# Attention of four images interleaved with the routing of the four before; running averages first; projections by four images; scores in four row groups

## The edit

Attention and routing become one block, with every loop unrolled. In the steps of the four images of quad t, routing of quad t-1 is placed in pieces behind each image, and its last pieces in quad t+1. All averages are made in the steps of quad 0 or before. Keys, queries and values are made for four images at once. The scores of an image are four matmuls, each with 32 of the 128 rows (two heads); the key spread is over two heads. The largest score is subtracted inside the exponential of ScalarE, head by head (eight instructions), instead of by GpSimd. The output bias goes in by a matmul of one row. The row copy and the move into 108 partitions are made quad by quad. Tiles of attention lie in the memory of the experts' weights, so four of the eight parts of the second weights are fetched at the end of attention, and others in between.

```diff
+# TensorE
+            def keys(f):
+                pe.wait_ge(q["xT_ok"], f + 1)
+                pe.matmul(F, wide[:, D:2 * D], xT, start=True, stop=True).then_inc(q["k_done"], 1)
...
             def scores(i):
+                f, b = i // QUAD, i % QUAD
...
+                if i >= 1:
+                    pe.wait_ge(q["s_masked"], i)
+                for g in range(PAIRS):
+                    at_g = slice(2 * DK * g, 2 * DK * g + 2 * DK)
+                    if g >= 2:
+                        pe.wait_ge(q[f"s_first{g % 2}"], i + 1)
+                    pe.matmul(ps_s[0:N, g % 2, 2 * N * (g // 2):2 * N * (g // 2) + 2 * N],
+                              qT[f % 2][at_g, N * b:N * b + N], kx[f % 2][at_g, :, N * b:N * b + N],
+                              start=(g < 2), stop=(g >= 2), skip_group_check=True
+                              ).then_inc(q[f"s_first{g}" if g < 2 else "s_done"], 1)
...
+            for t in range(QUADS):
+                i, s = QUAD * t, t - 1
+                turn_probs(i + 1)
+                if t >= 2:
+                    ranks(s - 1)
+                    turn_gates(s - 1)
+                turn_o(i)
+                scores(i + 3)
+                project_out(i)
...
+                weigh(i + 1)
+                if t >= 2:
+                    second_bias(s - 1)
+                if t == 0:
+                    cema(4)
+                    cema(5)
...
+# ScalarE
+            def exponent(i):
+                act.wait_ge(q["s_max"], i + 1)
+                for h in range(HEADS):
+                    nc.scalar.activation(prob[i % 2][:, h, :], prob[i % 2][:, h, :], ACT.Exp, bias=low[i % 2][:, h:h + 1],
+                                         scale=-1.0).then_inc(q["p_ok" if h == HEADS - 1 else "p_part"], 1)
...
+# VectorE: one quad; routing in pieces behind the images
+            for t in range(QUADS):
+                i, s = QUAD * t, t - 1
+                normalise(i)
+                mask_scores(i + 2)
+                minima(i + 2)
+                accumulate(i)
...
+                if t >= 2:
+                    route_slots(s - 1)
...
+                i = QUAD * t + 1
...
+                if t >= 2:
+                    route_rest(s - 1)
+                if t >= 1:
+                    statistics(s)
...
+                i = QUAD * t + 2
...
+                if t + 2 < QUADS:
+                    spread_keys(t + 2)
+                if t >= 1:
+                    route_tops(s)
...
+                i = QUAD * t + 3
...
+                if t >= 1:
+                    route_gates(s)
+            for s in range(QUADS - 2, QUADS):
+                if s == QUADS - 1:
+                    statistics(s)
+                    route_tops(s)
+                    route_gates(s)
+                route_slots(s)
+                route_rest(s)
...
+# DMA queue
+            def retile(t):
+                sp.wait_ge(q["r_ok"], QUAD * t + QUAD)
+                sp.dma_start(h1_dram[QUAD * t:QUAD * t + QUAD].rearrange("b n d -> n b d"),
+                             r[:, QUAD * t:QUAD * t + QUAD, :]).then_inc(q["h1_out"], 16)
+                sp.wait_ge(q["h1_out"], 16 * t + 16)
...
+                sp.dma_start(rr(t), mine_t.rearrange("(p c) d -> p c d", c=COLS)).then_inc(q["rr_in"], 16)
...
+            retile(7)
+            for g in range(LATE_W2, GROUPS):
+                fetch_w2(sp, g)
```

More of the change, by code:

```diff
@@ L1060, in shifts @@
                                    op0=ALU.mult, op1=ALU.mult).then_inc(q["shift_ok"], 1)
+HEADS, DK = 8, 16
+HALF = HEADS // 2
+PAIRS = HEADS // 2
+HEAD_AT = [0, 1, 4, 5, 2, 3, 6, 7]
+CHUNK = 16
+CHUNKS = D // CHUNK
+NDIM = 16
+UNROLL = 8
+MINE = 20
+KPAD = 2 * N - 1
 GROUPS, EXPERTS = 8, 8
@@ new lines, in attend_and_route @@
+        EARLY_W1 = -(-RUN * (CHUNKS + 1) // (EXPERTS * HID))
+        LATE_W2 = GROUPS - 4
+        late = LATE_W2 * EXPERTS * HID
+        xn = carve(w2_sb, late + 2 * EXPERTS * HID, N, [B, D])
+        prob = [carve(w2_sb, late + HEADS * N * k, N, [HEADS, N]) for k in range(2)]
+        probT = carve(w2_sb, late + HEADS * N * 2, N, [HEADS, N])
+        kx = [carve(w2_sb, late + HEADS * N * (3 + k), D, [2, QUAD * N]) for k in range(2)]
+        xT = carve(w2_sb, late + HEADS * N * 5, D, [QUAD * N])
@@ new lines, in attend_and_route @@
+        on = [carve(w2_sb, late + HEADS * N * 5 + QUAD * N + D * k, N, [D]) for k in range(2)]
+        oT = [carve(w2_sb, late + HEADS * N * 5 + QUAD * N + 2 * D + N * k, D, [N]) for k in range(2)]
+        r = r_home[0:N, :, :]
+        ident = sb("ident_c", [PART, PART])
+        bias = sb("bias", [N, D])
+        ones_row = sb("ones_row", [1, N])
+        mask = sb("mask", [N, N])
+        pair_of = sb("pair_of", [D, 2])
+        head_of = sb("head_of", [D, PAIRS, 2])
+        st = sb("st", [N, B, 6])
@@ new lines, in attend_and_route @@
+        mean = sb("mean", [N, B])
+        gap = sb("gap", [N, B])
+        rstd = sb("rstd_c", [N, B])
+        half = sb("half_c", [PART, B])
+        shift = sb("shift_c", [N, B])
+        halves = ((0, B // 2), (B // 2, B))
+        qT = [sb(f"qT{k}", [D, QUAD * N]) for k in range(2)]
+        vx = [sb(f"vx{k}", [N, QUAD, HEADS, DK + 1]) for k in range(2)]
+        low = [sb(f"low{k}", [N, HEADS]) for k in range(2)]
+        inv = [sb(f"inv{k}", [N, HEADS]) for k in range(2)]
+        blank = sb("blank", [PART, SLOT])
@@ L1120, in route @@
-        xT = [sb(f"xT_d{k}", [D, COLS * ROWS]) for k in range(2)]
+        st_d = sb("st_d", [ROWS, COLS, 6])
+        mv_d = sb("mv_d", [ROWS, COLS, 2])
+        below_d = sb("below_d", [ROWS, COLS])
+        rstd_d = sb("rstd_d", [ROWS, WIDE])
+        shift_d = sb("shift_d", [ROWS, WIDE])
+        xn_d = sb("xn_d", [ROWS, COLS, D])
+        rows = [sb(f"rows{k}", [ROWS, COLS, PICKS, SLOT]) for k in range(ROW_TILES)]
+        xT_d = sb("xT_d", [D, COLS * ROWS])
         place = sb("place", [ROWS, WIDE, PICKS])
@@ L1139, in route @@
         share = sb("share", [ROWS, 2, 2, COLS, GROUPS])
-        gates = [sb(f"gates{k}", [ROWS, COLS, GE]) for k in range(2)]
-        gates_T = [sb(f"gates_T{k}", [GE, COLS * ROWS]) for k in range(2)]
+        gates = sb("gates", [ROWS, COLS, GE])
+        gates_T = sb("gates_T", [GE, COLS * ROWS])
         slot_row = sb("slot_row", [ROWS, COLS, GE])
@@ L1177, in route @@
-        q = {n: sem("d_" + n) for n in names}
+        ps_s = bank("ps_s", 2)
+        ps_p = bank("ps_p", 2)
+        ps_f, ps_o, ps_l, ps_g = bank("ps_f"), bank("ps_o"), bank("ps_l"), bank("ps_g")
+        S = ps_s[0:N, :, 0:HALF * N].rearrange("p a (h j) -> p a h j", h=HALF)
+        F = ps_f[:, 0, 0:QUAD * N]
+        V = ps_f[0:N, 0, :]
+        O = ps_o[0:N, 0, 0:HEADS * (DK + 1)].rearrange("p (h d) -> p h d", h=HEADS)
+        OT = ps_o[:, 0, 160:160 + N]
+        W = ps_o[0:N, 0, 256:256 + D]
@@ new lines, in _ @@
+            for (lo, hi), name in zip(halves, ("h_in", "h_rest")):
+                sp.dma_start(r_home[0:PATCHES, lo:hi, :], h_dram[lo:hi].rearrange("b n d -> n b d")).then_inc(q[name], 16)
+                sp.dma_start(r_home[PATCHES:N, lo:hi, :], txt[lo:hi].rearrange("b n d -> n b d")).then_inc(q[name], 16)
+            for c in range(CHUNKS):
+                start = response[c * CHUNK:c * CHUNK + 1, 0:1]
+                if c >= 2:
+                    sp.wait_ge(q[f"hankel_in{c % 2}"], 16 * (c // 2))
+                sp.dma_start(hankel[c], bass.AP(start.tensor, start.offset, [[1, N], [KPAD, CHUNK], [1, N]])
+                             ).then_inc(q[f"hankel_in{c % 2}"], 16)
@@ new lines, in _ @@
+            sp.wait_ge(q["cema_added"], CHUNKS)
+            retile(0)
+            fetch_w2(sp, 0)
+            fetch_w2(sp, 1)
+            retile(1)
+            fetch_w2(sp, 2)
+            fetch_w2(sp, 3)
+            retile(2)
+            fetch_w1(sp, 0)
+            fetch_w1(sp, 1)
+            retile(3)
+            fetch_w1(sp, 2)
+            fetch_w1(sp, 3)
+            retile(4)
+            for g in range(4, EARLY_W1):
+                fetch_w1(sp, g)
+            retile(5)
+            retile(6)
@@ L1244, in scatter @@
+            def scatter(s, cols):
+                for c in cols:
                     for k in range(PICKS):
                         nc.gpsimd.indirect_dma_start(
-                            out=slots_dram, out_offset=bass.IndirectOffsetOnAxis(ap=slot[u][:, k, b:b + 1], axis=0),
-                            in_=rows[u][:, b, k, :], in_offset=None).then_inc(scattered[u], 16)
-            slots_known = pool.alloc_register("slots_known")
-            pool.reg_mov(slots_known, SLOT_INT)
-            with pool.Fori(0, QUADS // 2) as j:
-                for u in range(2):
-                    scatter(2 * j + u, u)
@@ new lines, in scatter @@
+                            out=slots_dram, out_offset=bass.IndirectOffsetOnAxis(ap=slot[s % 2][:, k, c:c + 1], axis=0),
+                            in_=rows[s % ROW_TILES][:, c, k, :], in_offset=None).then_inc(scattered[s % ROW_TILES], 16)
+            root(0)
```

(294 more changed lines are left out.)

1000 lines of the change are left out of this document (350 added, 650 removed).

## What the kernel has to compute

```python
h = tok(x)                                   # 112x112 images, 16x16 patches with shifts: 49 tokens, + 32 of text = 81 tokens of 128
def attn(x):                                 # x: layernorm(h), 32 images x 81 x 128
    q, k, v = split(x @ W_qkv + b_qkv)       # 8 heads of 16
    dots = q @ k.T * 16 ** -0.5 * causal     # masked dots are 0, not -inf
    out = softmax(dots) @ v @ W_out + b_out
    cema = scan of 16 decaying averages per channel, summed   # = a Toeplitz matrix per channel
    return w[0] * out + w[1] * cema
def ffn(x):                                  # x: layernorm(h), 2592 tokens
    c1 = top 2 of 8 groups, softmax          # of x @ g1
    c2 = top 2 of 8 experts in each group    # of x @ g2
    return sum over the picks of c1 * c2 * (relu(x @ W1 + b1) @ W2 + b2)   # 4 of 64 experts a token
h = h + attn(layernorm(h)); return h + ffn(layernorm(h))
```

## Where the time went without the edit

| what | us |
|---|---|
| median of three runs (lowest, highest) | 804.17 (802.97, 804.42) |
| profiled execution, its span | 796.48, 794.7 |
| busy in the span: TensorE | 462.3 (58%) |
| VectorE | 432.4 (54%) |
| ScalarE | 267.9 (34%) |
| GpSimd | 340.4 (43%) |

### Profiler output for the unedited kernel

How to read it: one execution, slowest core, us unless ns; L and a number is a source line. 1 busy time by engine, 2 the same in 40 slices (tenths; PEclk the granted TensorE clock), 3 DMA queues, 4 the chain that set the end, 5 groups by cost and what they waited for, 6 DMA issues and landing times. The chain is left out here.

```text
span 794.7 us, 16269 instructions
## 1 busy us (share of the span) xinstructions
PE 462.3 (58%) x3380; PEld 394.2 (50%) x3381; DVE 432.4 (54%) x1437; ACT 267.9 (34%) x776; POOL 340.4 (43%) x400
## 2 busy tenths in 40 slices
PE   0029912999999981323232214677778777768710
PEld 0029901788787871322121113676667666657610
DVE  2348828677666743956473713444545544545418
ACT  0012202555555531322221102444545444534400
POOL 2034435333333322475757561455555455544520
PEclk9999955899999985555555556889998899987965
DMA  8920038145996104011111111222222222211126
GB/s 158 175 58 14 20 90 243 42 142 150 223 205 188 36 1 138 14 46 29 43 28 43 32 40 39 56 56 60 64 65 61 62 61 64 63 42 34 29 89 246
DMA packets 80191, 64.59 MB, mean 81 GB/s; under 512 B 21926, under 2 KB 72511, under 8 KB 80160
## 3 DMA queue, kind: packets, MB, share of 16 engines
q1 hardware_dynamic: 67804, 48.04, 24.9%
q0 software_dynamic: 9472, 11.13, 5.0%
q10 hardware_dynamic: 2884, 5.05, 2.3%
HBM read 45.58 MB, written 22.69 MB: 86 GB/s over the span
## 5 line engine op out<-in xcount | busy, mean ns | idle before, releaser
L1687 POOL DMA_INDIRECT expert_results<-y_e,place_e x144 | 139.8, 971 | 138.4 <-DVE place_e L1797 58.1
L1725 PE MATMUL ps_eh<-xT_e,w_now 128*128 128x128 f32 x576 | 109.8, 321 | 32.5 <-ACT w_now L1759 30.6
L1735 PE MATMUL ps_ey<-w_sb,hidT_e 128*128 x576 | 109.2, 319 | 31.4 <-issue 27.0
L1245 POOL DMA_INDIRECT expert_slots<-rows,slot x96 | 95.1, 991 | 58.5 <-issue 28.0
L1725 PEld LDWEIGHTS ps_eh<-xT_e,w_now 128*128 128x128 f32 x576 | 90.4, 224 | 42.0 <-ACT w_now L1759 38.5
L1735 PEld LDWEIGHTS ps_ey<-w_sb,hidT_e 128*128 128x128 f32 x576 | 89.6, 222 | 40.6 <-issue 38.0
L791 POOL TENSOR_TENSOR prob<-prob,top 81x648 f32<-81x648 f32 x32 | 40.5, 1266 | 108.8 <-DVE top L954 108.8
L1790 DVE TENSOR_SCALAR hidT_e<-ps_eh,b_now 128x128 f32<-128x128 f32 x144 | 50.5, 351 | 55.3 <-PE ps_eh L1725 34.0
L1800 DVE TENSOR_SCALAR y_e<-ps_ey,x_e 128x128 f32<-128x128 f32 x144 | 50.1, 348 | 54.4 <-PE ps_ey L1735 45.4
L1754 ACT COPY xT_e<-ps_ex 128x128 f32<-128x128 f32 x144 | 37.9, 263 | 121.2 <-PE ps_ex L1719 61.7
L1759 ACT COPY w_now<-w_sb 128x256 f32 x144 | 58.5, 406 | 13.0 <-issue 9.6
(11 more groups left out here) (230 smaller groups left out, 927.1 us busy)
## 6 DMA issues: line engine op xcount, KB each, us to landing
x_e<-expert_slots SPq DMA_DIRECT2D x144, 65.0 KB
w_sb<-in_L_ffn_W_dram SPq DMA_DIRECT2D x8, 1024.0 KB, 9.3
expert_slots<-blank SPq DMA_DIRECT2D x1, 4225.0 KB, 31.6
image<-in_x_dram SPq DMA_DIRECT2D x5, 756.0 KB, 27.5
hankel<-impulse_response SPq DMA_DIRECT2D x8, 410.1 KB
w_sb<-expert_results SPq DMA_DIRECT2D x4, 648.0 KB
w_sb<-expert_results ACTq DMA_DIRECT2D x4, 648.0 KB
expert_results<-y_e,place_e POOLq DMA_INDIRECT x144
```

The lines of the kernel that those rows point to most:

```text
L1245: nc.gpsimd.indirect_dma_start(out=slots_dram, out_offset=bass.IndirectOffsetOnAxis(ap=slot[u][:, k, b:b + 1], axis=0), in_=rows[u][:, b, ...
L1687: nc.gpsimd.indirect_dma_start(out=results_dram, out_offset=bass.IndirectOffsetOnAxis(ap=place[u][:, 0:1], axis=0), in_=y[u][:, :], in_off ...
L1725: mm = pe.matmul(ps_h[w][:, half, 0:TILE], w1_now[w][:, D * half:D * half + D], xT[w][:, :], start=True, stop=True)
L1735: mm = pe.matmul(ps_y[v][:, 0:D], hidT[v][:, half, :], w2[:, D * half:D * half + D], start=(half == 0), stop=(half == 1))
```

## Timing with the edit

Slower: a run takes 8.0% more time than it did.

| | before | after |
|---|---|---|
| median of 10 runs each (lowest, highest), us | 802.26 (796.81, 804.42) | 865.57 (863.72, 867.33) |
| ratio, 95% interval | | 1.080 (1.0775 to 1.0824) |
| span of the profiled execution, us | 794.7 | 865.4 |
| granted clock, mean over the span | 0.786 | 0.685 |
| first transposition of the experts, us | 487.3 | 554.1 |

The kernel is 63 us slower where 74 us less were forecast. From the first transposition of the experts to the end it takes 311.3 us, before 307.4; so the time went in attention and routing. Runs more than 1.5% above the fastest of the same kernel are left out of every comparison (844.28 and 848.46 us of the changed kernel with full-row scores, whose profile is of the first of these, and 851.65 and 857.78 us of the same kernel with useless work added).

What follows compares the result with a forecast made beforehand. VectorE was to become the limit, at 27 us a quad with waits. From 133 us, 40 + 7 x 27 + about 30 + 15 put the experts near 407, 83 earlier: 722 from 804, said as 728 for unseen waits, range 695 to 765.

Steps and rivals of the forecast that it cites:

- 40 us for the lead-in and the first quad: Start of the merged block, from 133 us: lead-in and first quad with all averages were to take 40 us.
- seven quads of 27 us: Merged attention and routing after the first quad: seven groups of four images at 27 us each, 189 us together.
- 45 us from the last image to the experts: End of routing: about 30 us to route the last quad, 15 for its scatter and the tables.
- 804 less 83: Whole kernel: from 804 us, experts starting 83 us earlier, near 407 instead of 490; the prediction wrote 722.
- TensorE's 3.5 us an image, 17 us a quad with the routing: Attention: overlapping row-group scores and keys and queries for four images cut TensorE from 4.76 us an image to 3.5.
- 23 us of VectorE a quad, and waits make it 27: Merged quads: VectorE 10 us attention, 10.8 routing, about 2 row statistics; waits between engines in fixed order make it 27.
- The way to the other side: Merged quads: instruction order couples four engines, TensorE idles, clock falls to 0.50, quad 38 us, kernel near 810; slower 0.04.
- The experts and the final sum: Stages after routing: claimed to stay as they are, so the earlier start of the experts carries to the end.

## Looking back

### Why the prediction was wrong

It forecast 728 us; the kernel took 865.57, 63 us more than before and 137 more than forecast. The prediction had 40 us for the lead-in and the first quad, seven quads of 27 us, and 45 us from the last image to the experts. The run had 82 (133 to 215.0), seven of 40.3, and 56.8 (497.3 to 554.1). That is 42, 93 and 12 us more, 147 together: the experts start at 554 us and not at 407. (In the prediction's own sum, 804 less 83 is 721 and not 722, which changes nothing.) Two steps failed.

- **Main cause of the slowdown: the scores in row groups of 32 left TensorE's clock at 0.50 through all of attention. The step that failed is TensorE's 3.5 us an image, 17 us a quad with the routing.** That goes with the old clock of 0.99; the prediction counted only that row groups overlap. At 0.50 TensorE was busy for 168.30 of the 200 us from 240 to 440, 34 us of each quad of 40.3 us. Two of the five windows of 40 us (busy us and instructions of TensorE, its weight loads, VectorE, ScalarE, GpSimd; then granted clock, DMA share, GB/s):

```profile
280.00:320.00 40.00, 32.89 (x179) 24.96 (x178) 20.87 (x64) 15.53 (x48) 10.62 (x13) 0.50 0.24 75
320.00:360.00 40.00, 33.20 (x183) 26.05 (x182) 21.09 (x65) 16.10 (x52) 10.90 (x13) 0.50 0.25 77
```

  Put alone into the old kernel, row groups took it from 808.07 to 900.49 us, an image from 4.77 to 8.06 us, with TensorE busy for 50.00 of 50 us at a clock of 0.50 where it had been at 0.99. The other way round, the changed kernel with nothing altered but its scores over all 128 rows, same count and columns, ran in 828 to 833 us, at a mean clock over the span of 0.74 to 0.75 in place of 0.68 to 0.69: 35 of the 63 us. With the routing taken out of the way the changed attention took 7.78 us an image at 0.50, with TensorE busy for 96% of it, and 5.92 with full rows at 0.79 to 0.91. The amount of work was sized about right: half of 7.5 us is 3.7, an estimate in which all of it follows the clock.
- **The step "23 us of VectorE a quad, and waits make it 27" failed in the waits; the 93 us in the quads are here and in the clock together.** VectorE's work was sized well: busy for 63.89 of 120 us in 240 to 360 us, 21.5 us of each 40.3 us quad. The waits were 18.8 us, not 4. By the list of waits of that stretch (us in total, times, longest), over about three quads:

```profile
DVE r L1383 <- PE ps_o L1179: 33.8, 11, 3.8
DVE top_d L1424 <- remote: 11.5, 2, 5.7
DVE inv L1371 <- PE ps_o L1168: 4.8, 6, 1.1
DVE top_d L1424 <- PE ps_l L1192: 2.9, 1, 2.9
```

  and TensorE's waits for VectorE over 240 to 440 us, about five quads:

```profile
PE ps_o L1174 <- DVE w_sb L1375: 25.8, 5, 5.8
```

  For each image VectorE divides, then waits some 3 us for TensorE to turn, score ahead, project and add the bias; then it accumulates and does a piece of routing. Once a quad VectorE waits up to 5.7 us before it searches the top two, and TensorE then waits as long for that search. (What ended the waits called remote the profile does not name.) The prediction added VectorE's work and saw a limit; the order makes a ring in which the two engines take turns.
- **How much of a quad is ring and how much is clock was not separated.** Part of each turn is the slow clock, but a higher clock did not mend the quads: with full-row scores a quad took 39.0 us at a clock of 0.50 to 0.71 by windows of 40 us, and with useless matmuls in TensorE's waits on top 38.3 us at about 0.8. Both edits also give TensorE more to do, and no run broke the ring with the routing left in it; so that the ring sets the quad is argued from the waits and not shown by an edit. Full rows made the lead-in shorter, its end 199.3 us and not 215.0. Even so the kernel took 1.0278 times what the old one took.
- **The lead-in was 40 us and measured 82.** The averages' 256 instructions, one every 0.13 us or so, and the first quad ran at 0.50; TensorE was busy for 49.31 of the 50 us from 150 to 200.
- **The way to the other side was named, with half of the mechanism and too small a chance (0.04).** It had engines coupled by the order of instructions, the clock at 0.50, a quad of 38 us, and 810 us. The coupling and the quad came about so. But it looked for the low clock in an idle TensorE alone: in 150 to 280 us TensorE was 95% busy and the clock low all the same, and in the old kernel with row-group scores there was no idle time at all.
- **What was right:** overlap does pay. Routing moved behind the last image made the changed kernel 942.89 us in one run, 77 more. The experts and the final sum stayed about as they were (311.3 us, before 307.4).

Not settled: how the row groups hold the clock down (32 rows, or running two at a time); why the new attention needs 5.92 us an image with full rows and no routing in it, where the old needed 4.77 with the averages. Projections by four images, eight exponentials, the bias as a matmul of one row and the single buffers of the ring were not tried apart.

### What to carry to other kernels

Look at the granted clock of the very stage before making its matmuls smaller or narrower, and again after: a stage that lives at the upper clock can lose far more by falling to the lower one (3.3 us an image here, in the old kernel with row-group scores alone) than a shorter instruction saves. When the work of two stages is interleaved, add up the ring of one turn, engine by engine in program order, and not the busiest engine's work: here 21.5 us of VectorE's work and 34 us of TensorE's became a quad of 40.3 us, and with TensorE's work cut to some 30 us by full-row scores it was still 39.0. Try each part of such a change alone first; the row-group scores alone would have shown 92 us.

### What the runs showed of the hardware that was not expected

TensorE can be busy without a break at its lower level of 1.2 GHz. In the old kernel with row-group scores it was busy for 50.00 of 50 us and 80.00 of 80 us at a granted clock of 0.50, and the old kernel's scores of 128 rows in the same place went with 0.99. The Trainium skill, in "TensorE: Matmul & The Clock Gate", Part 1, says that "the default state is throttled, and activity releases the throttle"; the rows here show that busy time, as the profile counts it, does not tell whether that happens.

Useless work can make a kernel faster, if only a little: 104 matmuls whose results nobody reads (208 instructions) raised the clock of the quads, from 240 us on, from 0.50 to between 0.67 and 0.76, and the changed kernel took 857.0 us in place of 865.57 (1.0579 of before in place of 1.080).

Row groups gave little where they were used. The score matmuls of an image took 1.72 to 1.75 us in row groups, two at a time, and 2.42 us over all rows at the same clock of 0.50, 1.4 times as long; at the upper clock the full rows took 1.31. The Trainium skill, in "TensorEngine Tiling (Array Packing)", section Theoretical Speedup, gives up to four times for a dimension of 32 or less; these kernels let two run at a time and no more, so no run here could show four, and even of two they got only 1.4.
